# Set-up of a graph layer rewritten: order of loads, engines of the small steps, ring loaded in advance

**Profiler page.** The page is one execution under the profiler, slowest core; times in us unless marked ns, Lnnn a source line. Parts: engine busy times, 40 slices in busy tenths (PEclk is TensorE's granted clock), DMA queues, the critical chain, the costliest instruction groups (busy, mean ns, idle before and its releaser), DMA issues.

```text
span 394.0 us, 6743 instructions; the slowest of 8 cores (386.3 to 394.0 us)
## 1 busy us (share of the span) xinstructions
PE 334.6 (85%) x2436; PEld 312.1 (79%) x2436; DVE 308.2 (78%) x535; ACT 220.7 (56%) x381; POOL 66.1 (17%) x69
## 2 busy tenths in 40 slices
PE   2985797944999898998899998999989999999730
PEld 1752585634999898998899998999988999999620
DVE  2259999847999598997899999999943444339996
ACT  3564362343554254884777776776428482597711
POOL 0104054200000000003400000000004133337732
PEclk9999899985999999999899999999999999999975
DMA  7994350039997999979999978882000000000002
GB/s 192 272 309 151 121 199 2 1 82 311 322 303 129 318 325 322 329 285 284 328 342 324 316 256 306 267 322 115 2 3 2 2 0 2 2 0 2 0 29 80
DMA packets 24485, 68.53 MB, mean 174 GB/s; under 512 B 2304, under 2 KB 15488, under 8 KB 19328
## 3 DMA queue, kind: packets, MB, share of 16 engines
q1 hardware_dynamic: 24448, 68.06, 53.6%
HBM read 67.00 MB, written 1.05 MB: 173 GB/s over the span
## 4 chain that ended last, share of the span: by engine, by line
PE 35%; DVE 27%; DMA 15%; issue 13%; ACT 4%; SPq 2%; POOL 2%; DVEq 0%; POOLq 0%; ACTq 0%
DMA ring_x_in<-x_chunks 9%; DVE ring_w_lo L849 7%; PE ps L127 6%; PE ps L746 6%; PE ps L129 5%; PE ps L128 5%; DVE ring_m L843 5%; PE ps L742 5%; PE ps L743 5%; DVE early_junk L527 4%; DMA ring_xt_slot<-xt_slices 2%; DMA ring_adj<-adj_chunks 2%; PE ps L1107 1%; DMA early_xt_raw<-xt_own 1%; DVE gate_num L1306 1%
## 5 line engine op out<-in xcount | busy, mean ns | idle before, releaser
L742 PE MATMUL ps<-ring_g_hi,ring_w_hi 128*128 128x258 f32 x512 | 128.6, 287 | 15.2 <-ACT ring_w_hi L767 15.2
L743 PE MATMUL ps<-ring_g_lo,ring_w_hi 128*128 128x258 f32 x512 | 128.1, 286 | 0.0
L742 PEld LDWEIGHTS ps<-ring_g_hi,ring_w_hi 128*128 128x128 f32 x512 | 99.0, 193 | 16.1 <-issue 16.1
L743 PEld LDWEIGHTS ps<-ring_g_lo,ring_w_hi 128*128 128x128 f32 x512 | 99.2, 194 | 0.0
L767 ACT ACTIVATE ring_w_hi<-ring_m 128x1024 fp32r<-128x1024 f32 x64 | 67.7, 1057 | 39.9 <-DVE ring_m L843 39.9
L843 DVE SCALAR_TENSOR_TENSOR ring_m<-he,q_all,ring_adj 128x1024 f32<-128x1024 f32 x64 | 81.4, 1272 | 5.4 <-DMA ring_adj<-adj_chunks 5.4
L849 DVE SCALAR_TENSOR_TENSOR ring_w_lo<-ring_m,ring_w_hi 128x1024 fp32r<-128x1024 f32 x64 | 78.1, 1220 | 3.3 <-ACT ring_w_hi L767 3.3
L746 PE MATMUL ps<-ring_g_hi,ring_w_lo 128*128 128x258 f32 x512 | 73.6, 286 | 2.6 <-DVE ring_w_lo L849 2.3
L746 PEld LDWEIGHTS ps<-ring_g_hi,ring_w_lo 128*128 128x128 f32 x512 | 66.7, 191 | 4.4 <-DVE ring_w_lo L849 4.3
L761 ACT ACTIVATE ring_g_hi<-ring_x_in,f_all 128x258 fp32r<-128x258 f32 x64 | 32.0, 501 | 29.5 <-DMA ring_x_in<-x_chunks 18.5
L856 DVE SCALAR_TENSOR_TENSOR ring_g_lo<-ring_x_in,f_all,ring_g_hi 128x258 fp32r<-128x258 f32 x64 | 30.8, 482 | 6.9 <-ACT ring_g_hi L761 6.9
(11 more groups left out here) (209 smaller groups left out, 636.8 us busy)
## 6 DMA issues: line engine op xcount, KB each, us to landing
ring_adj<-adj_chunks SPq DMA_DIRECT2D x32, 1024.0 KB, 10.2
early_x_sb<-x_chunks SPq DMA_DIRECT2D x8, 1024.0 KB, 7.7
ring_x_in<-x_chunks SPq DMA_DIRECT2D x32, 256.0 KB, 10.1
ring_xt_slot<-xt_slices SPq DMA_DIRECT2D x16, 512.0 KB, 8.3
early_xt_raw<-xt_own SPq DMA_DIRECT2D x4, 256.0 KB, 7.0
long_W_hz_raw<-W_hz SPq DMA_DIRECT2D x1, 1024.0 KB, 11.9
late_g_w_raw<-g_w SPq DMA_DIRECT2D x1, 1024.0 KB, 12.5
late_fe_w_raw<-fe_w SPq DMA_DIRECT2D x2, 512.0 KB, 19.1
```

Of the source, the lines that this page charges most:

```text
L742: nc.tensor.matmul(ps[:, s, 0:FE], w, g_hi[:, t % GR], start=begin, stop=False)
L743: nc.tensor.matmul(ps[:, s, 0:FE], w, g_lo[:, t % GR], start=False, stop=False)
```

**Starting point.**

| what | value |
|---|---|
| median of 3 runs | 395.43 us (394.81 to 396.43) |
| profiled execution, its own time | 395.83 us |
| its span on the slowest core | 394.0 us (cores 386.3 to 394.0) |
| busy: PE, DVE, ACT, GpSimd | 334.6, 308.2, 220.7, 66.1 us |
| set-up's end, first mask tile of the loop | 91.60 us |

**Reference program.**

```python
Wh = h @ W
e = leaky_relu(Wh @ a_src + (Wh @ a_dst).T, 0.2)
attn = softmax(where(adj > 0, e, -9e15), axis=1)      # 8192 x 8192
h_attn = attn @ Wh
h_enh = silu(ln(Wh @ fe1_w + fe1_b)) @ fe2_w + fe2_b
B, C, dt = split(Wh @ W_bcdt + b_bcdt, 3, axis=1)
ab = softmax(dt + A, axis=1) * B @ abp_w + abp_b
h_part, z = split((Wh * ab) @ W_hz + b_hz, 2, axis=1)
hs = (h_part * silu(z) + h_part * D) @ out_w + out_b
hs = hs * (1 + C @ cp_w + cp_b)
g = sigmoid(silu(ln(concat(h_attn, hs) @ g1_w + g1_b)) @ g2_w + g2_b)
out = layernorm(x + ln(g * h_attn + (1 - g) * hs + h_enh))
```

**Change tried.** In the set-up, W_hz, out_w and abp_w are loaded ahead of all chunks of x. The low parts of W_hz and out_w are subtracted on DVE, not GpSimd; D is added on ACT. The product with abp_w is one plain float32 product and needs no parts. The output projection goes over k outside and over its two output blocks inside, waiting for each k by itself. The partition extremes of d are taken by a transpose on PE, a DVE reduction and a product with ones. x_sb now lies at the start of the arena, under the adjacency ring, and each ring chunk is loaded as soon as the x chunks under it are used; the constant columns of x_in are set early. The r factor's exponential, the last u part and the last state blocks change their places, and the orders of jobs on all engines are new.

```diff
-EARLY = {"W": (FK, F), "W_bcdt": (FK, 3 * S), "abp_w": (1, F), "W_hz": (FK, 2 * DI), "out_w": (DK, F)}
+EARLY = {"W": (FK, F), "W_bcdt": (FK, 3 * S), "W_hz": (FK, 2 * DI), "out_w": (DK, F)}
 LATE = {"g1_w": (GK, G1), "fe1_w": (FK, DI), "g2_w": (GK, F), "fe2_w": (DK, F)}
-HIGH_ORDER = ("W", "W_bcdt", "abp_w", "W_hz", "out_w")
-
-
-JOBS = [("wh", 0), ("wd", 0), ("dt", 0), ("b", 0), ("wh", 1), ("dt", 1), ("s", 0), ("dt_turn", 0), ("b", 1), ("s", 1), ("dt_turn", 1), ("a_turn", 0),
-        ("c", 0), ("c", 1), ("a_turn", 1), ("abp", 0), ("abp", 1), ("hz0", 0), ("hz1", 0), ("hz2", 0), ("hz3", 0),
-        ("hz0", 1), ("hz1", 1), ("out", 0), ("hz2", 1), ("hz3", 1), ("out", 1)]
+HIGH_AT = {"W": 1, "W_bcdt": 2, "W_hz": 3, "out_w": 5}
+LOW_AT = {"W": ("low_v", 1), "W_bcdt": ("low_p", 1), "W_hz": ("low_v", 3), "out_w": ("low_v", 4)}
+
+
+JOBS = [("wh", 0), ("wd", 0), ("dt", 0), ("wh", 1), ("dt_turn", 0), ("dt", 1), ("b", 0), ("s", 0), ("dt_turn", 1), ("a_turn", 0), ("c", 0), ("b", 1), ("abp", 0),
+        ("a_turn", 1), ("s", 1), ("c", 1), ("hz0", 0), ("abp", 1), ("hz1", 0), ("hz2", 0), ("hz3", 0),
+        ("hz0", 1), ("hz1", 1), ("out", 0), ("hz2", 1), ("max", 0), ("hz3", 1), ("ext", 0), ("out", 1)]
...
+    x_sb = early("x_sb", [P, X_SLOTS, SCAN, F])
+    xt_hi = early("xt_hi", [P, GROUPS, FK, COLS], F32R)
+    xt_lo, xt_raw = first.overlaid("xt", [P, GROUPS, FK, COLS])
...
+        weight("W_hz")
         for t, n in ((cpw_row, "cp_w"), (bc_row, "b_c"), (cpb, "cp_b"), (D_col, "D")):
             sp.dma_start(t, d[n].partition_broadcast(P)).then_inc(sem["in_rows"], 16)
-        scan(0)
-        weight("abp_w")
-        weight("W_hz")
-        for c in range(1, X_SLOTS):
+        weight("out_w")
+        sp.dma_start(abp_w[:, :], d["abp_w"]).then_inc(sem["in_abp_w"], 16)
+        for c in range(X_SLOTS):
             scan(c)
...
-        def add_D(g, m):
-            pool.wait_ge(sem["sz"], g * DK + m + 1)
-            nc.gpsimd.tensor_scalar(sz[:, m], sz[:, m], 1.0, D_col, ALU.mult, ALU.add).then_inc(sem["sd"], 1)
...
-        low("W_bcdt", slice(0, S)).then_inc(sem["weight_lo"], 1)
-        low("abp_w").then_inc(sem["weight_lo"], 1)
-        low("W_hz").then_inc(sem["weight_lo"], 1)
-        add_D(0, 0), add_D(0, 1)
-        low("out_w").then_inc(sem["weight_lo"], 1)
-        add_D(0, 2), add_D(0, 3), add_D(1, 0), add_D(1, 1), add_D(1, 2), add_D(1, 3)
-        pool.wait_ge(sem["loc"], 3)
-        nc.gpsimd.partition_all_reduce(keep["ext"][:, :], loc[:, 0:2], P, RED.max).then_inc(sem["ext"], 1)
+        low("W_bcdt", slice(0, S)).then_inc(sem["low_p"], 1)
+        keep["x_ones"]()
...
-            weight(pe, "abp_w")
-            pe.wait_ge(sem["ab_hi"], g + 1)
-            pe.wait_ge(sem["ab_lo"], g + 1)
+            pe.wait_ge(sem["in_abp_w"], 16)
+            pe.wait_ge(sem["ab"], g + 1)
             for b in range(FK):
-                product(nc, bank(pe, "abp", g, b, "h0", g * FK + b + 1), hi["abp_w"], lo["abp_w"], lambda k: ab_hi[:, g], lambda k: ab_lo[:, g],
-                        1, slice(b * P, (b + 1) * P)).then_inc(sem["abp_mm"], 1)
-
-        def hz(g, m):
+                nc.tensor.matmul(bank(pe, "abp", g, b, "h0", g * FK + b + 1), abp_w[:, b * P:(b + 1) * P], bb[:, g], start=True, stop=True).then_inc(sem["abp_mm"], 1)
...
+            out = [bank(pe, "out", g, b, "hs", g * FK + b + 1) for b in range(FK)]
+            for k in range(DK):
+                parts(k)
+                for b in range(FK):
+                    cols = slice(b * P, (b + 1) * P)
+                    nc.tensor.matmul(out[b], hi["out_w"][:, k, cols], u_hi[:, k], start=(k == 0), stop=False)
+                    nc.tensor.matmul(out[b], lo["out_w"][:, k, cols], u_hi[:, k], start=False, stop=False)
+                    last = nc.tensor.matmul(out[b], hi["out_w"][:, k, cols], u_lo[:, k], start=False, stop=(k == DK - 1))
+                last.then_inc(sem["out_mm"], 1)
+
+        def turn_extremes():
+
+            pe.wait_ge(sem["loc"], 3)
+            out = bank(pe, "max", 0, 0, "loc", 4)
+            nc.tensor.transpose(out[0:2, 0:P], loc[:, 0:2], ident[:, :]).then_inc(sem["max_mm"], 1)
+
+        def spread_extremes():
+
+            pe.wait_ge(sem["loc"], 5)
+            out = bank(pe, "ext", 0, 0, "loc", 6)
+            nc.tensor.matmul(out[:, 0:2], one[0:2].broadcast_to([2, P]), both[0:2, :], start=True, stop=True).then_inc(sem["max_mm"], 1)
+
+        project(0), wd_row(), dt(0), project(1), dt_turn(0), dt(1), b_part(0), s_row(0), dt_turn(1), a_turn(0), c_row(0), b_part(1), abp(0), a_turn(1)
+        s_row(1), c_row(1), hz(0, 0), abp(1), hz(0, 1), hz(0, 2), hz(0, 3)
+        hz(1, 0), hz(1, 1), out_part(0), hz(1, 2), turn_extremes(), hz(1, 3, (0,)), spread_extremes(), hz(1, 3, (1,)), out_part(1)
...
+        def add_D(g, m):
+            act.wait_ge(sem["in_rows"], 64)
+            act.wait_ge(sem["sz"], g * DK + m + 1)
+            nc.scalar.activation(sz[:, m], sz[:, m], ACT.Identity, bias=D_col).then_inc(sem["sd"], 1)
+
         def u_high(g, m):
             act.wait_ge(sem["u"], g * DK + m + 1)
             if g:
-                act.wait_ge(sem["out_mm"], g * FK)
+                act.wait_ge(sem["out_mm"], (g - 1) * DK + m + 1)
             nc.scalar.copy(u_hi[:, m], sz[:, m]).then_inc(sem["u_hi"], 1)
 
         high("W"), xt_high(0), high("W_bcdt"), wh_parts(0), xt_high(1)
         act.wait_ge(sem["wd_mm"], 1)
         nc.scalar.copy(wd[:, :], made("wd", 0)[:, 0:F]).then_inc(sem["wd"], 1)
-        dt_copy(0), b_copy(0), wh_parts(1), dt_copy(1), high("abp_w"), s_copy(0), softmax(0), b_copy(1), s_copy(1), high("W_hz"), softmax(1)
-        ab_high(0), c_copy(0), ab_high(1), c_copy(1), h0_high(0), h0_high(1)
-        z_silu(0, 0), z_silu(0, 1), u_high(0, 0), z_silu(0, 2), high("out_w"), u_high(0, 1), z_silu(0, 3), u_high(0, 2), u_high(0, 3)
-        z_silu(1, 0), z_silu(1, 1), u_high(1, 0), z_silu(1, 2), u_high(1, 1), z_silu(1, 3), u_high(1, 2), u_high(1, 3)
-
+        high_part("W_hz", 0), dt_copy(0), wh_parts(1), high_part("W_hz", 1), softmax(0), dt_copy(1), b_copy(0), high("out_w"), s_copy(0), softmax(1)
+        b_copy(1), c_copy(0), h0_high(0), s_copy(1), c_copy(1), h0_high(1)
+        z_silu(0, 0), add_D(0, 0), z_silu(0, 1), add_D(0, 1), u_high(0, 0), z_silu(0, 2), add_D(0, 2), u_high(0, 1), z_silu(0, 3), add_D(0, 3), u_high(0, 2)
+        z_silu(1, 0), add_D(1, 0), u_high(0, 3), z_silu(1, 1), add_D(1, 1), u_high(1, 0), z_silu(1, 2), add_D(1, 2), u_high(1, 1), z_silu(1, 3), add_D(1, 3)
+        u_high(1, 2)
         act.wait_ge(sem["factors"], 4)
         nc.scalar.activation(keep["f"][:, :], d_all[:, :], ACT.Exp, bias=rng[:, 3:4], scale=rng[:, 4:5]).then_inc(sem["qfr"], 1)
         nc.scalar.activation(keep["q"][:, :], d_all[:, :], ACT.Exp, bias=rng[:, 1:2], scale=1.0 - SLOPE).then_inc(sem["qfr"], 1)
+        act.wait_ge(sem["r_arg"], 1)
+        nc.scalar.activation(keep["he"][:, 0], keep["he"][:, 0], ACT.Exp, scale=SLOPE - 1.0).then_inc(sem["r_bc"], 1)
+        u_high(1, 3)
...
+        def low_hz(k):
+            dve.wait_ge(sem["weight_hi"], HIGH_AT["W_hz"] + k)
+            nc.vector.tensor_tensor(lo["W_hz"][:, k], raw["W_hz"][:, k], hi["W_hz"][:, k].bitcast(F32), ALU.subtract).then_inc(sem["low_v"], 1)
+
+        def low_out():
+            dve.wait_ge(sem["weight_hi"], HIGH_AT["out_w"])
+            nc.vector.tensor_tensor(lo["out_w"][:, :, :], raw["out_w"], hi["out_w"][:, :, :].bitcast(F32), ALU.subtract).then_inc(sem["low_v"], 1)
...
-        nc.vector.memset(in512, 1.0 / DI).then_inc(sem["in512"], 1)
-        low_W(), xt_low(0), wh_low(0), xt_low(1), dt_bias(), wh_low(1), c_weights(), maximum(0), scores(0), shares(0), scores(1), maximum(1), scores(2)
-        ab(0), shares(1), ab_low(0), scores(3), ab(1), ab_low(1), scores(4)
-        h0(0), h0_low(0), scores(5), h0(1), h0_low(1), scores(6, 7), u_part(0, 8, 9, 10, 11), u_product(1, 0), scores(12), u_product(1, 1), scores(13)
-        u_low(1, 0), scores(14), u_product(1, 2), scores(15), u_low(1, 1)
+        nc.vector.memset(in512, 1.0 / DI).then_inc(sem["one"], 1)
+        nc.vector.memset(one, 1.0).then_inc(sem["one"], 1)
+        low_W(), xt_low(0), wh_low(0), dt_bias(), xt_low(1), c_weights(), low_hz(0), maximum(0), wh_low(1), low_hz(1), shares(0), scores(0), ab(0), maximum(1), low_out(), scores(1)
+        shares(1), scores(2), ab(1), h0(0), h0_low(0), scores(3, 4), h0(1), scores(5), h0_low(1), scores(6, 7)
+        u_product(0, 0), scores(8), u_low(0, 0), u_product(0, 1), scores(9), u_low(0, 1), scores(10), u_product(0, 2), scores(11), u_low(0, 2)
+        scores(12), u_product(0, 3), scores(13), u_low(0, 3), scores(14), u_product(1, 0), scores(15), u_low(1, 0)
 
         dve.wait_ge(sem["d_made"], TILES)
         nc.vector.tensor_reduce(loc[:, 0:1], d_all[:, :], AX.X, ALU.max).then_inc(sem["loc"], 1)
         nc.vector.tensor_reduce(loc[:, 2:3], d_all[:, :], AX.X, ALU.min).then_inc(sem["loc"], 1)
         dve.wait_ge(sem["loc"], 2)
```

(107 more changed lines are left out.)

8 lines of the change are left out of this document (1 added, 7 removed).

**Outcome.** Run time went down by 3.9%.

The kernel after the change takes 381.36 us (median of 4, 377.24 to 388.63) against 395.33 us: a ratio of 0.9609, with a 95% interval of 0.9544 to 0.9675, so about 14 us or 4% faster.

A forecast was written before the change was run, and what follows sets the result against it. The prediction took the set-up chain before the first mask tile at 91.60 us as the bound, with DVE nearly full, then GpSimd's reduction and the first adjacency chunk. 395.4 - 15.5 (set-up) - 2 (loop) gives 378 us, range 371 to 387.

The forecast's parts named there:

- Sum for the loop's start: Set-up before the tile loop: about 9 + 2 + 6 us, less 1 or 2, so it starts near 76, not 91.6.
- DVE's stalls beside GpSimd: Set-up on DVE: without standing still beside GpSimd, and with work moved, scores end some 9 us earlier, near 68.
- PE can follow: Set-up on PE: W_hz's low part is no longer ready only at 36 us; PE's work from there takes about 34.
- Extremes over PE: After the scores: the extremes go over PE in about 3 us instead of 5.2, counted as 2 us gained.
- Ring loaded ahead: Before the first mask tile: with the ring loaded in advance it waits only for the exponentials, 6 us gained.
- 2 us back inside the loop, through the clock: Tile loop: without PE's 10.52 us idling and half-clock start, 1 or 2 us come back; 2 us added.
- The rival named ahead: Set-up and loop start: new orders make engines wait, DMA queue runs dry; time 397 us, chance of slower 0.03.

**Why the forecast held, and which of its terms were wrong.**

The measured 14 us come from the set-up. The fifth mask tile of the loop starts 14.0 us earlier in the mean of the cores (101.1 to 87.1 us). Read from one kernel to the other, DVE's scores end 11.4 us earlier, the range factors follow them by 4.3 instead of 5.6 us, and the first mask tile follows the factors by 3.7 instead of 7.7 us; the loop's opening then takes 2.7 us longer. So the main cause is that the scores end earlier.

But by itself that would have been worth nothing at the loop's start, and this is what putting parts back shows. With the new orders kept, the fifth mask tile moves by 3.5 us when GpSimd subtracts W_hz and out_w and adds D again, by 6.5 us more when it also reduces the extremes, and by 4.9 us more when the ring is loaded behind that reduction; together 15.0, one more than the change gained. In that last kernel the scores still end 7.1 us earlier than before the change, and the fifth tile starts 1.0 us later. The scores' lead is kept only because the reduction of the extremes no longer stands on GpSimd behind the additions of D, with the ring behind it: 11.5 of the 15 us, in this order of putting back (the ring alone, put back first, cost 0.2). Two measures differ here: over whole executions, the cores whose clock stayed above 0.93 gained 16.9 us by the change and kept 3.8 with all three parts back, while the fifth tile kept none; where that rest comes from is open. Of the parts in every one of these kernels, the plain product with abp_w takes 1.3 us of subtractions off DVE ahead of the last score; the k-major output projection was not tried singly.

The forecast was 378 us, 371 to 387; 381.4 lies in it. By its steps:

- **Sum for the loop's start, 76 us instead of 91.6.** The profiled core has 76.68. But the loop's opening then takes longer (5.0 us from first to second mask tile, not 2.3), because the last u part, a wait for PE and two state blocks stand in it. The sum had at most 2 us for this and for ScalarE's work together. On the slowest profiled cores the fifth tile moved by 12.2 us (102.5 to 90.3), not by 15.5. This is the term that was mis-sized, and it is most of the missing 3 us.
- **DVE's stalls beside GpSimd, about 9 us with the moved work.** On the profiled cores the scores end 8.6 us earlier, near the forecast; in the mean of the cores 11.4. The stalls are real: the score line fell by 7.4 us (30.5 to 23.1 us). DVE's three subtractions of about 1.2 us eat half of it, and with GpSimd's elementwise work put back the scores ended only 3.5 us later. Over all cores the 11.4 us are, by DVE's timelines up to the last score: 7.3 us less in score instructions, 3.4 more in the three subtractions, 2.9 less in u products and their low parts, 1.3 less for abp_w, and 3.3 us less waiting, nearly all of it ahead of 26 us. That last item stands in no term of the forecast. The Trainium skill, "SBUF — State Buffer", section "Who interferes with whom", says that a DVE instruction with two SBUF inputs contends with a GpSimd instruction that reads SBUF. The trace agrees: 3.55 us for one of 0.69 us beside a subtraction of 4.58 us.
- **PE can follow, because W_hz's low part is ready before 36 us.** The reason was misread. In the kernel before that part was ready at 36.0 us, but PE's first product with W_hz started at 45.59, released by the low part of h from DVE. In the kernel after it starts at 40.53.
- **Extremes over PE, about 2 us.** From one kernel to the other it is 1.3 us (5.6 to 4.3). What the forecast did not see is what it avoids: in the kernel before GpSimd's last addition of D was over (76.8 us) when the scores ended (77.2); with the new orders it would not have been. On one core with GpSimd's jobs put back the scores ended at 68.2 us, the last addition at 72.8, and the reduction's gap of 5.45 us came behind that. Over PE the factors begin 4.3 us behind the last score, over GpSimd with the same orders 10.7 us. In the new orders the term is therefore 6.5 us at the fifth tile, as long as the additions are on GpSimd too. The reduction was not put back without them; from the 1.3 us above it would cost little there, which is an estimate.
- **Ring loaded ahead, 6 us.** From one kernel to the other the first mask tile follows the factors 4.0 us sooner (7.7 to 3.7). Put back, loading behind the last score costs 4.9 us when the reduction is on GpSimd, 0.2 us by itself. What paid was that the ring's constant columns, which GpSimd writes, and so its loads, no longer wait behind the reduction. Loading before the last score is made is worth nothing measurable (0.9564 without it, 0.9609 with it, intervals overlapping).
- **2 us back inside the loop, through the clock.** From the fifth to the last mask tile the mean over the cores went from 180.0 to 177.7 us, and on the slowest ones from 182.0 to 180.0. The size came out, but the reason is not borne out, so this is in part luck. PE no longer idles 10.52 us ahead of the loop, and the windows at 0.50 and 0.56 of the clock are gone but for a dip to 0.74. Yet on the profiled core of the kernel before the clock was back at 1.00 in the stretch of the fifth tile (100 to 104 us). And with only the constant columns written first in that kernel, the clock still fell (0.53 from 84 to 88 and 0.62 from 88 to 92 us on one core), while the cores whose clock later stayed full took 178.1 us from the fifth to the last tile. Single cores of one execution differ by more than 2 us (177.1 to 182.0 before, 175.8 to 180.0 after). What gives the 2 us stays open.
- **The rival named ahead (orders make engines wait, the DMA queue runs dry).** Both show, and neither cost what the rival said. DVE waits up to 6.19 us for small rows issued behind W_hz. With the rows ahead of W_hz the latest fifth tile came at 88.1 instead of 90.7 us and the mean did not move; what it is worth at the end stays open. The DMA engines rest from 80 to 84 us between the early loads and the loop's, but the long load at the late weights took 20.68 us, before 20.43.

**What to carry to other kernels.**

Undo a change's parts together as well as singly: here two parts cost 0.2 and 3.5 us alone, while with the reduction they were worth 15 at the loop's start, because each only uncovers the next wait of one chain. Before moving work forward, follow what comes after it to the queue it stands in; an engine's last small job can hold a reduction back that the whole loop needs. Look for small loads that the first steps need behind a large one. Here such a load made DVE wait up to 6.19 us; moving it ahead took that wait away and drew the cores together, though DVE then waited for the large one on several cores and the mean start of the loop stayed.

**What was not expected of the hardware.**

- The profile shows 0.37 us for the reduction over partitions on GpSimd, but an idle gap of 5.51 to 5.75 us under "issue" stands ahead of it on all eight cores of the kernel before. The gap is counted from GpSimd's previous instruction, and on core 7 it begins at 76.8 us, before the reduction's input is there (77.7 us). The Trainium skill, "GPSIMD Engine Reference", section "Instruction dispatch", tells of about 6 us for loading code at the first call of a loaded routine, with no visible instruction; the gap agrees in size. That the gap is this loading is not shown.
- That gap is not constant. With the ring's loads running beside it, it was 6.38 to 10.96 us in the kernel before with its constant columns first, and 5.45 to 7.14 us in the kernel with GpSimd's three jobs back and the ring ahead; with no ring loads running and the same orders it was 5.64 to 6.41. What lengthens it no run took apart.
